# A graph network on one core: head rows, degree roots, last normalisations and a narrower segment table

**Profile.** The page is one execution under the profiler, slowest core; times in us unless marked ns, Lnnn a source line. Parts: engine busy times, 40 slices in busy tenths (PEclk is TensorE's granted clock), DMA queues, the critical chain, the costliest instruction groups (busy, mean ns, idle before and its releaser), DMA issues. The chain is left out here.

```text
span 6632.4 us, 99980 instructions
## 1 busy us (share of the span) xinstructions
PE 4408.2 (66%) x20833; PEld 3170.1 (48%) x20833; DVE 4426.2 (67%) x12127; ACT 2636.0 (40%) x6493; POOL 4699.6 (71%) x4787
## 2 busy tenths in 40 slices
PE   7776544498898989989989989000008880005988
PEld 3322111377786767767767767000007770004666
DVE  8666554877888865558867766455436666666776
ACT  1332222355664223332245555344433332333555
POOL 3776777476777877778877757677677767776664
PEclk9575555799998999999999999555559995557999
DMA  1001000367995559975599966798668984557998
GB/s 20 2 2 12 2 2 14 102 203 259 304 307 170 144 182 302 306 256 145 143 346 397 393 222 200 274 307 309 204 202 299 307 289 145 153 154 275 362 350 293
DMA packets 559148, 1385.95 MB, mean 209 GB/s; under 512 B 162837, under 2 KB 321234, under 8 KB 559042
## 3 DMA queue, kind: packets, MB, share of 16 engines
q0 software_dynamic: 206240, 498.61, 26.3%
q1 hardware_dynamic: 296066, 578.31, 25.8%
q10 hardware_dynamic: 56736, 308.03, 11.5%
HBM read 913.84 MB, written 470.69 MB: 209 GB/s over the span
## 5 line engine op out<-in xcount | busy, mean ns | idle before, releaser
L1136 POOL DMA_INDIRECT in_n<-seg_d,ends_d x1955 | 1898.9, 971 | 687.0 <-issue 571.2
L1192 ACT COPY xT_n<-ps_n 128x512 f32<-128x512 f32 x975 | 509.1, 594 | 1373.9 <-PE ps_n L1153 1373.9
L1166 PE MATMUL ps_n<-w_g,xT_n 128*128 128x256 f32 x3128 | 761.9, 394 | 56.5 <-DVE u_n L1276 55.8
L1205 ACT ACTIVATE u_n<-u_n,scale_n 128x256 f32<-128x256 f32 x1564 | 796.6, 595 | 1.4 <-ACT u_n L1205 1.4
L1166 PE MATMUL ps_n<-w_root,xT_n 128*128 128x256 f32 x3128 | 765.4, 395 | 45.6 <-DVE u_n L1295 45.1
L1166 PEld LDWEIGHTS ps_n<-w_g,xT_n 128*128 128x128 f32 x3128 | 584.0, 193 | 185.6 <-issue 102.9
L1166 PEld LDWEIGHTS ps_n<-w_root,xT_n 128*128 128x128 f32 x3128 | 587.0, 194 | 174.1 <-issue 88.3
L1295 DVE TENSOR_TENSOR u_n<-ps_n,in_n 128x512 f32<-128x512 f32 x588 | 402.9, 685 | 383.0 <-DMA in_n<-seg_d,ends_d 231.6
L1153 PE MATMUL ps_n<-ident,in_n 128*128 128x128 f32 x3910 | 487.1, 275 | 83.9 <-DVE in_n L1256 43.5
L634 POOL DMA_INDIRECT sorted_lo<-outrec_lo,to_lo x400 | 385.5, 964 | 221.1 <-ACT to_lo L567 188.5
L1015 PE MATMUL ps_e<-acc_e,carry_d 128*128 128x260 f32 x8 | 3.3, 502 | 782.0 <-DVE acc_e L935 781.3
(11 more groups left out here) (366 smaller groups left out, 9868.1 us busy)
## 6 DMA issues: line engine op xcount, KB each, us to landing
in_n<-x SPq DMA_DIRECT2D x195, 768.0 KB
in_n<-x SPq DMA_DIRECT2D x130, 780.0 KB
x<-u_n ACTq DMA_DIRECT2D x130, 768.0 KB
y<-u_n ACTq DMA_DIRECT2D x130, 768.0 KB
in_n<-y SPq DMA_DIRECT2D x130, 768.0 KB
seg_d<-acc_e SPq DMA_DIRECT2D x600, 130.0 KB
seg_d<-res_e SPq DMA_DIRECT2D x400, 130.0 KB, 3.1
x<-u_n ACTq DMA_DIRECT2D x65, 780.0 KB
```

Of the source, the lines that this page charges most:

```text
L1136: pool.indirect_dma_start(out=inp[s][0][0:pp, q, :], out_offset=None, in_=ins[0][0][:, :], in_offset=bass.IndirectOffsetOnAxis(ap=o.ends[0 ...
L1166: last = pe.matmul(out_ps[0:pp, g, q * D:(q + 1) * D], xT[:, s % 2, g, z:z + pp], matrix[:, c, :], start=(bias is None and c == 0), stop=( ...
L1192: last = act.copy(xT[:, s % 2, g, 0:m * D], turn_ps[:, g, 0:m * D])
L1205: last = act.activation(u[s][0:pp, q, 0:D], u[s][0:pp, q, 0:D], ACT.Identity, bias=scale[0:pp, s, q, 1:2], scale=scale[0:pp, s, q, 0:1])
```

**Old kernel.**

| what | value |
|---|---|
| median of 3 runs | 6649.1 us (6642.34 to 6653.65) |
| profiled execution | 6634.22 us, span 6632.4 us |
| busy POOL, DVE, PE, ACT | 71%, 67%, 66%, 40% of the span |
| n1: 2434 to 2930 us | POOL busy 378.41 of 496.00 us, DMA share 0.90 |
| n2: 3325 to 3850 us | POOL busy 380.64 of 525.00 us, DMA share 0.99 |
| n3: 4164 to 4683 us | POOL busy 383.11 of 519.00 us, DMA share 0.86 |
| n4: 4949 to 5479 us | POOL busy 381.10 of 530.00 us, DMA share 0.88 |

**Reference program.**

```python
x = layernorm(x + sage(x))      # mean over incoming edges (weighted): agg @ Wl.T + bl + x @ Wr.T, relu, + x
x = layernorm(x + rgcn(x))      # two layers, 16 relations of block-diagonal matrices, + x @ root
x = layernorm(x + conv(x))      # segment_sum((x @ W + b)[col], row) / degree
x = layernorm(x + gcn_gat(x))   # dinv = rsqrt(degree incl. self loop); gcn, relu, attention, relu
# x: 50000 x 256 float32, 25000 edges (src, dst)
```

**Patch.** Four parts. In the two edge passes with a matrix (e0, e3) the wait for the fetched head rows is moved behind the product of the carried rows. The square root of the degrees (391 columns) and its reciprocal, at the end of n0 before, are computed at the start of n3. In the passes with a layer norm (n0, n2, n3, n5) three of the six row groups of the last full batch are normalised by VectorE, the other three by ScalarE as before, and the store waits for both. The passes e1, n1, e2, n2, e4 and n4 use the 256-column table of e3 in place of the 260-column one. Besides, an edge pass clears one slot of acc and not eight, and the rows of zeros that e1 stored in the wide table are stored by the attention pass.

```diff
@@ edge_pass, VectorE
-                    link(dve, dve.memset(acc[:, :, :], 0.0))
+                    link(dve, dve.memset(acc[:, SLOTS - 1, :], 0.0))
...
-                    dve.wait_ge(put_head.sem, put_head.at(16))
                     dve.wait_ge(pe_step.sem, pe_step.at(1))
+                    if matrix is None:
+                        dve.wait_ge(put_head.sem, put_head.at(16))
                     if matrix is not None:
                         link(dve, dve.tensor_copy(carried[:, :], ps[:, 2, 0:aw]))
                         marks["carried"] = chain.base
                         dve.wait_ge(pe_step.sem, pe_step.at(3))
+                        dve.wait_ge(put_head.sem, put_head.at(16))
                         link(dve, dve.tensor_tensor(headrow[:, 0:D], headrow[:, 0:D], ps[:, 3, 0:D], ALU.add))
@@ node_pass
+                def shared_rows(n):
+                    return R // 2 if norm and isinstance(n, int) and n == NBATCH - 1 else 0
@@ node_pass, ScalarE
                         act.wait_ge(acc_ready[s].sem, acc_ready[s].at(i + 1))
-                        for q in range(r):
+                        for q in range(r - shared_rows(n)):
...
                         act.wait_ge(batch_out[s].sem, batch_out[s].at(i + 1))
+                        if shared_rows(n):
+                            act.wait_ge(tail_out.sem, tail_out.at(1))
...
+                    if kind == "conv":
+                        act.activation(cnt_nodes[:, :], cnt_nodes[:, :], ACT.Sqrt, bias=ones[:, 0:1]).then_inc(act_step.sem, 1)
+                        act_step.close(1)
...
-                    if kind == "sage":
-                        s = NBATCH % BSLOTS
-                        act.wait_ge(acc_ready[s].sem, acc_ready[s].at(rounds(s)))
-                        act.activation(cnt_nodes[:, :], cnt_nodes[:, :], ACT.Sqrt, bias=ones[:, 0:1]).then_inc(act_step.sem, 1)
-                        act_step.close(1)
@@ node_pass, VectorE, at the end of means()
+                        m = shared_rows(n)
+                        if m:
+                            dve.wait_ge(acc_ready[s].sem, acc_ready[s].at(i + 1))
+                            for q in range(r - m, r):
+                                last = dve.tensor_scalar(u[s][0:pp, q, 0:D], u[s][0:pp, q, 0:D], scale[0:pp, s, q, 0:1], scale[0:pp, s, q, 1:2],
+                                                         ALU.mult, ALU.add)
+                            last.then_inc(tail_out.sem, 1)
...
                     if kind == "conv":
+                        dve.wait_ge(act_step.sem, act_step.base)
+                        link(dve, dve.reciprocal(dinv[:, :], cnt_nodes[:, :]))
...
-                    if kind == "sage":
-                        dve.wait_ge(act_step.sem, act_step.base)
-                        link(dve, dve.reciprocal(dinv[:, :], cnt_nodes[:, :]))
@@ attention_pass, SyncE, first instruction
+                    sp.dma_start(seg[EP:EP + P, :], no_sum[:, :]).then_inc(load[0].sem, 16)
@@ the passes
-        edge_pass("e1", ed, x1, D, seg_d, DW, w_rel, rel=rel_w[0], without=no_sum)
-        node_pass("n1", ed, ((seg_d, DW), (x1, D)), y1, "rgcn1", matrix=mats["root1"])
-        edge_pass("e2", ed, y1, D, seg_d, DW, w_rel, rel=rel_w[1])
+        edge_pass("e1", ed, x1, D, seg_s, D, w_rel, rel=rel_w[0])
+        node_pass("n1", ed, ((seg_s, D), (x1, D)), y1, "rgcn1", matrix=mats["root1"])
+        edge_pass("e2", ed, y1, D, seg_s, D, w_rel, rel=rel_w[1])
...
-        node_pass("n2", ed, ((seg_d, DW), (y1, D), (x1, D)), x2, "rgcn2", matrix=mats["root2"], bias=bias3["bias2"])
+        node_pass("n2", ed, ((seg_s, D), (y1, D), (x1, D)), x2, "rgcn2", matrix=mats["root2"], bias=bias3["bias2"])
...
-        edge_pass("e4", ed, x3, DW, seg_d, DW, None)
-        node_pass("n4", ed, ((seg_d, DW), (x3, DW)), y3, "gcn", matrix=mats["g1"])
+        edge_pass("e4", ed, x3, DW, seg_s, D, None)
+        node_pass("n4", ed, ((seg_s, D), (x3, DW)), y3, "gcn", matrix=mats["g1"])
```

More of the change, by code:

```diff
@@ L158, in gnn_kernel @@
         batch_out = [counter(f"batch_out{k}") for k in range(BSLOTS)]
+        tail_out = counter("tail_out")
         sum_ready = [counter(f"sum_ready{k}") for k in range(PAIRS)]
@@ L1374, in node_pass @@
                 if norm:
+                    tail_out.close(1)
                     for c in (deviation, var_ready, rstd_ready):
@@ L1449, in _ @@
                             sp.wait_ge(c.sem, c.at(16 * ((ITERS + 1 - h) // 2)))
+                    sp.wait_ge(load[0].sem, load[0].at(16))
                 @block.vector
@@ L1595, in attention_pass @@
                     c.close(ITERS)
+                load[0].close(16)
                 ready.close(2)
```

**Effect.** About level: a run takes 0.25% less time than it did.

The changed kernel took 6627.66 us (median of 7 runs, 6618.65 to 6635.08) beside 6643.53 us for the kernel before (7 runs, 6634.67 to 6653.65). The ratio is 0.9975 with a 95% interval of 0.9963 to 0.9986: faster by 0.14 to 0.37%, 15.9 us between the medians.

The account below looks back on a forecast made before the run. Passes run one after the other, so savings at their ends count in full, while GpSimd's issue sets the pace of the second and fifth node passes. Gains of 7.7 + 5 + 1 + 4 = 17.7 us gave 6631 us, range 6618 to 6644.

Parts of the forecast that it names:

- Carried rows: Ends of e0 and e3: running the carried rows' product beside the head-row fetch saves 3.9 and 3.8 us, 7.7 us together.
- Last normalisations: Ends of four node passes: three rows moved to VectorE save 1.5 us each, less some lost to queued transfers: 5 us.
- Degree roots: End of the first node pass: roots move to the fourth's start, hidden by its first gathers; estimated gain 1 us.
- Narrow table: Only the third node pass gains: a quarter of its traffic shrinks by 1.5%, some 2 us, plus a cleaner row: 4 us.
- a cleaner row: Third node pass: a cleaner table row may give a little more than the 2 us from fewer bytes; 4 us in all.
- The way to slower: Third node pass: transfers collide, 24.2 us of waits double, about 6656 us; chance of slower by over 0.2%: 0.05.

Follow-up runs that it names:

- e0: Not a run: the kernel's first edge pass, with a matrix; its fetch to put-back of head rows took 8.1 us before the change and 4.4 after.
- e3: Not a run: the kernel's fourth edge pass, with a matrix; its fetch to put-back of head rows took 8.0 us before the change and 4.3 after.

**Why the total was right and two of its four terms were not.**

The prediction was 6631 us, 17.7 us below the 6649.1 us that it had for the kernel before (three runs; over seven the median is 6643.53); measured were 6627.66 us beside 6643.53, a gain of 15.9 us and a ratio of 0.9975 (0.9963 to 0.9986). The main cause is what it named first: less work at the ends of passes, where every engine waits for the last one. All of the change but the narrow table gave a ratio to the kernel before of 0.9979 (0.9968 to 0.9989), and the narrow table alone gave 1.0 (0.999 to 1.001). In the two traces the ends are shorter by 16.6 us. Each of the three parts at the ends, alone, is too small to be told from no gain at all (0.999, 0.9991 and 0.9995, every interval reaching 1), so their single sizes are read from the traces.

**Carried rows, 7.7 us forecast.** The product of the carried rows was to run beside the fetch of the head rows and no longer behind it. Right. The time from the fetch of the head rows to their put-back fell from 8.15 to 4.41 us in the first edge pass and from 7.95 to 4.28 in the fourth, 7.4 us together. With this part alone the kernel's ratio was 0.999 (0.9979 to 1.0001). The passes without a matrix, which never had the product in that chain, show 4.2 us, and were the right yardstick.

**Last normalisations, 5 us forecast.** Three of ScalarE's last six rows were to go to VectorE. The mechanism was right and the discount was not needed. The prediction took half of ScalarE's 3.04 us in each of four passes and then gave some back for transfers still queued at the end of the third node pass. Its end is shorter by 1.46 us (8.12 to 6.66 us from the last Sqrt to the next pass), like the other three with 1.44 to 1.46, and the sum is 5.8 us. VectorE's three rows took 1.06 us and were over before ScalarE began its own. With this part alone the ratio was 0.9995 (0.9987 to 1.0004).

**Degree roots, 1 us forecast.** The square root of the degrees and its reciprocal were to leave the end of the first node pass for the start of the fourth. The place was right, and the step that failed is the size, put at "an estimate" of 1 us that rested on no row. The reciprocal of 128x391 numbers took 2.60 us, the square root 0.62, and both came after the last store had landed. The next pass now begins 3.36 us after the last store and not 6.71: 3.35 us. At the new place the same 2.60 us run beside GpSimd's first gathers. With the roots at the start of the second node pass instead the whole change gave 0.998 (0.9971 to 0.9988), no different within the noise. That reciprocal takes 6.6 ns a column, where a memset of the same 128x391 took 0.38 us, 1.0 ns a column. The Trainium skill says on the page "VectorE: DVE Perf Modes", in the section "First, the fixed hardware budget", that the reciprocal is an iterative divide with a repeat count of 8; the trace agrees in kind, at six to seven times the memset's price.

**Narrow table, 4 us forecast.** This step failed. It took the DMA share (the busy share of the core's 16 DMA engines) of 0.99 in the third node pass as the limit there, and made 1.5% fewer bytes in a quarter of the traffic into 2 us; the other 2 us, for "a cleaner row", rested on no row. With the narrow table alone that pass's gathers took 510.3 us from first to last, as the wide ones do (510.2 to 512.1 in five traces), with the DMA share still at 1.01. Bytes of one stream are not what ends last there. What GpSimd waited for in that pass was VectorE, and TensorE was busy for 479.93 of the 480 us from 3350 to 3830 before and for all 480 with the narrow table alone, at a granted clock of 1.00: the rows suggest TensorE as the limit, and no run tests it. What the prediction said of the second and fifth node passes holds: GpSimd issues gathers back to back at 0.97 to 0.98 us and a 0.30 us gap, and no gain from the row's width shows (497.9 to 501.7 us with the narrow table and 498.7 to 502.8 with the wide one in the second).

The gathers' transfers did become cheaper: GpSimd's queue took 25.6 to 25.7% of the engines' time in the traces with the narrow table and 26.3 to 26.5% with the wide one, some 3% less for 0.5% fewer bytes. Some two fifths of that came back in SyncE's queue, with 26.1 to 26.2% against 25.8 to 26.0. In the third node pass, from 3350 to 3830 us, nearly all of it did: GpSimd's queue had 27.3 to 27.5% and not 28.3 to 28.8, SyncE's 50.9 to 51.2% and not 49.7 to 50.3. The Trainium skill, "DMA: Bandwidth & Descriptors", "How a descriptor splits into AXI transactions", says that a descriptor is split into transactions of 256 bytes and a leftover, and that one which doesn't start on a 256-byte boundary also fetches bytes that it doesn't use. By that rule a row of 1040 bytes has a leftover and one of 1024 has none, if each row is a descriptor, which no run here shows. The fall of GpSimd's queue agrees with that, and no gain of the kernel's time followed.

**The way to slower** was that the third node pass's 24.2 us of waits for VectorE would double. They did not: over the whole pass they were 12.4 to 20.9 us in the three traces with the narrow table and 20.5 to 25.8 in the five with the wide one, and its length stayed.

That the total came so near is luck: the two errors, 4 us too much for the table and 3.2 too little for the roots and the normalisations, nearly cancelled.

**What to carry to other kernels.**

In a kernel of many passes with a barrier between them, price the end of each pass instruction by instruction: what stood on the chain to the barrier counted in full here, while 1.5% fewer bytes a row in the busy stretch before it showed no gain. Look up small operations on the chain in the timeline before estimating them, since the reciprocal of 391 columns cost 2.60 us there and the product of the carried rows 2.08. And compare a variant's repeated local stretches, not two whole traces, when the gain is smaller than the spread of the runs.

**What the runs showed that was not expected.**

The product of the carried rows ran at half speed in the kernel before. TensorE had been idle for 5.4 us, waiting through VectorE's copy for the fetch, and its granted clock in the stretch was 0.50, the 1.2 GHz level; the four matmuls took 2.08 us. Moved to right behind the last tile they found the clock at 1.00, the 2.4 GHz level, and took 1.13 us. The two stretches in e0, before and then after (us, busy time of PE, PEld, DVE, ACT and POOL with instructions, granted clock, DMA share, GB/s):

```profile
1513.40:1516.80 3.40, 2.76 (x6) 1.47 (x6) 0.02 (x1) 0.37 (x1) 0.00 (x0) 0.50 0.00 0
```

```profile
1510.20:1512.40 2.20, 1.57 (x6) 0.88 (x6) 0.03 (x1) 0.37 (x1) 0.00 (x0) 1.00 0.11 34
```

Over e0 and e3 of all eight traces, the product ran at 0.50 in all eight cases behind the fetch, after 5.3 to 7.2 us of idle time. In the eight cases beside it, six were at 1.00; in e3 of two traces the clock fell to 0.50 during or just before the product, after pauses of no more than 0.7 us, and it took 1.35 and 2.07 us. From fetch to put-back those two took 4.3 and 4.2 us like the rest: the fetch hides the product at either speed. But in the kernel before, the work behind the wait was on the path and at the dearer speed.

The fourth node pass, in which TensorE does nothing and GpSimd issues with only its gaps of 0.30 us, varied between 500.7 and 508.6 us from first to last gather, and no part of the change is shown to set that. The mean gather was 979 ns in the trace before and 999 ns in the one after: 19 and 37 of the 391 took 1.3 to 1.5 us, and most of the others 0.95. Those 7.7 us are most of why the two spans differ by less than the ends gained. The traces show where the slow gathers stand, as here in the change's own (start us, us, instruction; three additions of 0.68 us each are merged into one line):

```profile
4164.45 0.95 POOL L1143 DMA_INDIRECT in_n<-seg_s,ends_s  x1 [0.30 <-issue]
...
4165.07 1.89 DVE L1312 TENSOR_TENSOR u_n<-in_n 128x512 f32<-128x512 f32 x3
4165.70 1.47 POOL L1143 DMA_INDIRECT in_n<-seg_s,ends_s  x1 [0.30 <-issue]
...
4167.48 0.95 POOL L1143 DMA_INDIRECT in_n<-seg_s,ends_s  x1 [0.30 <-issue]
```

In the eight traces each of this pass's 357 gathers of over 1.1 us began while such an addition was running on VectorE, and of the 2344 that began with none running no gather took over 0.98 us. Where the addition had begun 0.06 to 0.5 us earlier, the gather ended 1.50 to 1.51 us after the addition's start, however long it had run by then: it behaves as if it waited for the addition's end, which no run tests. So the length of this pass goes with how many gathers begin beside an addition; what sets that number from one execution to the next stays open.
